# Adding the staged half to stored quarter tiles by accumulating transfers instead of on VectorE

**Trace summary.** One profiled execution on the slowest core, in us unless ns is written; L12 is line 12 of the kernel. 1 busy time (PEld: TensorE's weight loads), 2 busy tenths in 40 slices (PEclk: granted clock), 3 DMA queues, 4 the chain that ended last, 5 costly groups with the idle time before them and its releaser, 6 DMA issues.

```text
span 1299.7 us, 15462 instructions
## 1 busy us (share of the span) xinstructions
PE 1290.6 (99%) x5694; PEld 1065.5 (82%) x5694; DVE 957.0 (74%) x1033; ACT 459.0 (35%) x542; POOL 160.9 (12%) x277
## 2 busy tenths in 40 slices
PE   9999999999999999999999999999999999999998
PEld 7888888888888888888888888887888888888876
DVE  4547757456785686877578866769898887778998
ACT  3422222223234432232232443334443344443451
POOL 3001120111033210002101100111000110100021
PEclk9999999999999999999999999999999999999999
DMA  8886877669999865678978473572965987868477
GB/s 275 296 297 206 300 248 249 219 215 324 380 342 225 282 232 190 209 237 292 367 242 313 152 259 126 186 255 99 263 222 201 378 256 209 230 165 269 122 204 201
DMA packets 87837, 316.33 MB, mean 243 GB/s; under 512 B 15682, under 2 KB 15682, under 8 KB 81362
## 3 DMA queue, kind: packets, MB, share of 16 engines
q1 hardware_dynamic: 61298, 246.44, 54.7%
q0 software_dynamic: 26464, 68.90, 19.0%
HBM read 213.48 MB, written 102.83 MB: 243 GB/s over the span
## 4 chain that ended last, share of the span: by engine, by line
PE 90%; DVE 6%; issue 2%; DMA 1%; ACT 0%; POOLq 0%; DVEq 0%; POOL 0%; ACTq 0%
PE ps L1409 45%; PE ps L2586 35%; PE ps L1344 3%; PE ps L2535 2%; PE ps L1302 2%; DVE xq L2310 1%; PE ps L1323 1%; DVE b_lo L2329 1%; PE ps L2521 1%; DMA out_y<-stage_all 1%; DVE w_lo L2323 0%; DVE stage L2357 0%; DMA in_raw<-in_A 0%; DVE val L2441 0%; DVE uq L2354 0%
## 5 line engine op out<-in xcount | busy, mean ns | idle before, releaser
L1409 PE MATMUL ps<-b_hi,w_hi 128*128 128x512 f32 x880 | 342.6, 389 | 0.0
L1409 PE MATMUL ps<-b_hi,w_lo 128*128 128x512 f32 x880 | 342.4, 389 | 0.0
L1409 PE MATMUL ps<-b_lo,w_hi 128*128 128x512 f32 x880 | 342.3, 389 | 0.0
L2586 PE MATMUL ps<-b_lo,w_hi 128*128 128x512 f32 x784 | 259.3, 389 | 0.0
L2586 PE MATMUL ps<-b_hi,w_hi 128*128 128x512 f32 x784 | 257.7, 390 | 1.4 <-DVE stage L2357 1.2
L2586 PE MATMUL ps<-b_hi,w_lo 128*128 128x512 f32 x784 | 257.5, 389 | 0.0
L1409 PEld LDWEIGHTS ps<-b_hi,w_hi 128*128 128x128 f32 x880 | 165.2, 188 | 34.8 <-DVE w_lo L1008 0.5
L1409 PEld LDWEIGHTS ps<-b_hi,w_lo 128*128 128x128 f32 x880 | 165.2, 188 | 34.5
L1409 PEld LDWEIGHTS ps<-b_lo,w_hi 128*128 128x128 f32 x880 | 165.2, 188 | 34.3
L2156 ACT CAST w_hi<-wq 128x1024 fp32r<-128x1024 f32 x98 | 103.2, 1053 | 209.8 <-PE ps L2586 196.9
L2586 PEld LDWEIGHTS ps<-b_hi,w_hi 128*128 128x128 f32 x784 | 147.0, 188 | 33.5 <-DVE stage L2357 2.4
(11 more groups left out here) (199 smaller groups left out, 1291.1 us busy)
## 6 DMA issues: line engine op xcount, KB each, us to landing
wq<-w_ops SPq DMA_DIRECT2D x28, 1024.0 KB, 4.9
x_raw<-in_xT SPq DMA_DIRECT2D x55, 512.0 KB, 6.8
w_raw<-in_W SPq DMA_DIRECT2D x54, 512.0 KB, 6.7
xq<-in_xT SPq DMA_DIRECT2D x44, 512.0 KB, 6.0
out_y<-stage POOLq DMA_DIRECT2D x38, 512.0 KB, 5.8
w_sum<-x_raw SPq DMA_DIRECT2D x24, 512.0 KB, 7.8
out_y<-stage_all POOLq DMA_DIRECT2D x48, 256.0 KB, 6.5
wq<-w_sum SPq DMA_DIRECT2D x12, 1024.0 KB, 7.1
```

What stands on the lines that cost most here:

```text
L1409: last = pe.matmul(bank[:, :], w[n % 2][:, c, t * P:(t + 1) * P], x[:, 2 * j + c, :], start=(j == 0 and c == 0 and w is w_hi and x is b_hi ...
L2586: last = pe.matmul(out, w[:, h, c, col:col + P], b[:, 2 * (q % 2) + c // 2, c % 2, :], start=(po in (Q1, Q2, Q5, Q3) and i == 0), stop=(i ...
```

**Starting point.**

- median of 3 runs: 1302.94 us (1301.73 to 1303.19)
- the profiled execution: 1301.53 us, span 1299.7 us
- granted TensorE clock: 1.0
- TensorE matmul: 1290.6 us busy (99%), 5694 matmuls
- VectorE: 957.0 us (74%)
- ScalarE: 459.0 us (35%)
- GpSimd: 160.9 us (12%)
- HBM: 213.48 MB read, 102.83 MB written, 243 GB/s

**Task.**

```python
def reference(x, itok_B_3_7, itok_B_0_15, L0_cond_A, L0_cond_B, L1_cond_W, L1_cond_lora_A, L1_cond_lora_B):
    ...
        B_sel = B[adapter_ids]
        A_sel = A[adapter_ids]
        Bx = jnp.einsum('bni,bri->bnr', x, B_sel)
        out = jnp.einsum('bnr,bor->bno', Bx, A_sel)
        return out * SCALING
    ...
        base_out = jnp.einsum('bsi,io->bso', x, W)
        A = lora_A[adapter_indices]
        Bm = lora_B[adapter_indices]
        xr = jnp.einsum('bsi,bir->bsr', x, A)
        lora_out = jnp.einsum('bsr,bro->bso', xr, Bm)
        return base_out + lora_out * SCALING
    x = x + _L0_cond_ref(x, L0_cond_A, L0_cond_B, itok_B_3_7)
    x = x + _L1_cond_ref(x, itok_B_0_15, L1_cond_W, L1_cond_lora_A, L1_cond_lora_B)
    return x
```

**Modification.** There are four parts. (1) In M5 VectorE no longer adds stage to uq for C11, C22 and C12: GpSimd stores uq as soon as it is whole, and one unit later, when that store has landed, adds the staged tiles onto it by a second accumulating transfer. The staged tiles are then free for C22 only when these transfers of C11 have landed too. (2) Val keeps 96 rows: the last 32, the low part of the other layer, are set to zero once and no longer computed, so one subtraction is left. (3) VectorE's part of the split of the low-rank weights comes one unit later, where fin stood, and the difference T4 comes one unit later; (4) the two banks for the low-rank sums outside the products are taken in the other order.

```diff
@@ -23,6 +23,8 @@
 ALU = mybir.AluOpType
 
 P = 128
+
+KEPT = 96
 
 
 
@@ -910,7 +912,7 @@
                 act.wait_ge(tile_done, tile(b // 2 - 1, P5 if b % 2 else P4, 7) + 1)
             elif b == 1:
                 pass
-            act.copy(val[b % 2][:, :], j_ps[:, :]).then_inc(val_hi_done, 1)
+            act.copy(val[b % 2][:KEPT, :], j_ps[:KEPT, :]).then_inc(val_hi_done, 1)
 
         def p_copy(g):
             act.wait_ge(*unit_end(4 * g + 3))
@@ -1133,10 +1135,8 @@
         def val_split(b):
             dve.wait_ge(val_hi_done, b + 1)
             v = val[b % 2]
-            for c in (1, 3):
-                rows = slice(2 * R * c, 2 * R * (c + 1))
-                last = dve.tensor_tensor(v[rows, :], j_ps[rows, :], v[rows, :].bitcast(F32), ALU.subtract)
-            last.then_inc(val_ready, 1)
+            rows = slice(2 * R, 4 * R)
+            dve.tensor_tensor(v[rows, :], j_ps[rows, :], v[rows, :].bitcast(F32), ALU.subtract).then_inc(val_ready, 1)
 
         def p_add(a, g):
             dve.wait_ge(*unit_end(P_PRODUCTS[a] * UNITS + 4 * g + 3))
@@ -1196,6 +1196,8 @@
             dve.tensor_tensor(b_lo[:, c, :], x_raw[X11][:, c, :], b_hi[:, c, :].bitcast(F32), ALU.subtract
                               ).then_inc(x_ready if c else lo_half, 1)
 
+        for v in val:
+            dve.memset(v[KEPT:, :].bitcast(F32), 0.0)
         dve.wait_ge(eye_done, 2)
         eye_half(0)
         w_half(0)
@@ -1535,7 +1537,7 @@
             out.append(("t3", M1))
         if u == 1:
             out.append(("t2", mo))
-        if u == 2:
+        if u == 3:
             out.append(("t4", mo))
         return out
 
@@ -1608,7 +1610,7 @@
     lr_bank, lr_before, last_in = {}, {}, [None, None]
     for s, use in enumerate(lr_tiles):
         if use[2] != "bank":
-            bank = len(lr_bank) % 2 if use[0] >= unit(M5, 3) else 0
+            bank = (len(lr_bank) + 1) % 2 if use[0] >= unit(M5, 3) else 0
             lr_bank[s], lr_before[s] = bank, last_in[bank]
             last_in[bank] = s
     side_no = {s: i + 1 for i, s in enumerate(s for s, use in enumerate(lr_tiles) if use[2] in ("stage", "u2"))}
@@ -1655,9 +1657,6 @@
                 for h in range(2):
                     stage_uses.setdefault((GROUP[mo][c], h), []).append((mo, c))
     fin_no = {}
-    for n in range(LAST + 1):
-        if finish(n):
-            fin_no[finish(n)] = len(fin_no) + 1
     for t, _ in LAST_PARTS:
         fin_no[t] = len(fin_no) + 1
 
@@ -1814,7 +1813,8 @@
         i = uses.index((mo, c))
         if not i:
             return [(w_ready, F)] + first.region_free(2 * g + h)
-        return [(stage_stored[g][h], 16 * stage_stores(*uses[i - 1], h))]
+        stored = [(stage_stored[g][h], 16 * stage_stores(*uses[i - 1], h))]
+        return stored + ([(u_stored[uses[i - 1][1]], 16 * (3 + h))] if uses[i - 1][0] == M5 else [])
 
     def tmp_free(e):
 
@@ -1981,9 +1981,16 @@
 
         def store_fin(c, h):
 
-            pool.wait_ge(fin_done, fin_no[c, h])
+            pool.wait_ge(*quarter_done(M3, c, 2 * h + 1))
+            pool.wait_ge(*sides(M5, c, h, False))
             pool.dma_start(y_at(batch(1, c % 2), 4 * (c // 2) + 2 * h), uq[:, c, 2 * h:2 * h + 2, :]
                            ).then_inc(u_stored[c], 16)
+
+        def add_fin(c, h):
+
+            pool.wait_ge(u_stored[c], 16 * (2 * h + 1))
+            pool.dma_start(y_at(batch(1, c % 2), 4 * (c // 2) + 2 * h), stage[:, GROUP[M5][c], 2 * h:2 * h + 2, :],
+                           accum_op=ALU.add).then_inc(u_stored[c], 16)
 
         def store_fix(f):
 
@@ -2005,6 +2012,8 @@
                 load_in(5)
 
         def rest():
+            pool.wait_ge(tile_done, F)
+            pool.memset(val[KEPT:, :, :].bitcast(F32), 0.0).then_inc(zero_done, 1)
             for n in range(LAST + 2):
                 mo, u = at(n)
                 for f, use in enumerate(fix_plan):
@@ -2015,6 +2024,8 @@
                     if qpo == LAST_OF[c] and (count == 2 or t % 2):
                         if qmo in (M2, M7, M4):
                             store_stage(qmo, c, t // 2)
+                if finish(n - 1):
+                    add_fin(*finish(n - 1))
                 if finish(n):
                     store_stage(M5, *finish(n))
                     store_fin(*finish(n))
@@ -2137,7 +2148,7 @@
             for s in range(SLOTS):
                 sp.wait_ge(fix_stored[s], 16 * len(range(s, FIXES, SLOTS)))
             for c in range(4):
-                sp.wait_ge(u_stored[c], 16 * (2 * len(LAST_PARTS) if c == C21 else 2))
+                sp.wait_ge(u_stored[c], 16 * (2 * len(LAST_PARTS) if c == C21 else 4))
 
         return early, rest
 
@@ -2216,7 +2227,7 @@
         def val_split(i):
             act.wait_ge(join_done, JOINS + i + 1)
             act.wait_ge(tile_done, F)
-            act.copy(val[:, i, :], p_ps).then_inc(val_hi_done, 1)
+            act.copy(val[:KEPT, i, :], p_ps[:KEPT, :]).then_inc(val_hi_done, 1)
 
         def lr_copy(s):
 
@@ -2371,14 +2382,6 @@
                 target = uq[:, c, t, :]
             dve.tensor_tensor(target, lr_out(s), target, ALU.add).then_inc(lr_added, 1)
 
-        def fin(c, h):
-            pair = slice(2 * h, 2 * h + 2)
-            dve.wait_ge(*quarter_done(M5, c, 2 * h + 1))
-            dve.wait_ge(*quarter_done(M3, c, 2 * h + 1))
-            dve.wait_ge(*sides(M5, c, h, False))
-            dve.tensor_tensor(uq[:, c, pair, :], uq[:, c, pair, :], stage[:, GROUP[M5][c], pair, :], ALU.add
-                              ).then_inc(fin_done, 1)
-
         def add_last(t, count):
 
             h = t // 2
@@ -2436,10 +2439,10 @@
 
         def val_split(i):
             dve.wait_ge(val_hi_done, JOINS + i + 1)
-            for c in (1, 3):
-                rows = slice(2 * R * c, 2 * R * (c + 1))
-                last = dve.tensor_tensor(val[rows, i, :], p_ps[rows, :], val[rows, i, :].bitcast(F32), ALU.subtract)
-            last.then_inc(val_ready, 1)
+            rows = slice(2 * R, 4 * R)
+            dve.wait_ge(zero_done, 3)
+            dve.tensor_tensor(val[rows, i, :], p_ps[rows, :], val[rows, i, :].bitcast(F32), ALU.subtract
+                              ).then_inc(val_ready, 1)
 
         def j_base():
 
@@ -2484,8 +2487,8 @@
                         evict(q, t, count, c, begins)
                 for s in lr_to_read(n, 1, "stage", "u2"):
                     lr_add(s)
-                if finish(n):
-                    fin(*finish(n))
+                for i in lr_split_at.get(n - 1, []):
+                    lr_split(i)
                 for i in lr_split_at.get(n, []):
                     if i in less_no:
                         lr_less(i)
@@ -2496,8 +2499,6 @@
                     if key in ((M1, Q7), (M7, Q1), (M7, Q7)):
                         in_sum(*key)
                     in_split(*key)
-                for i in lr_split_at.get(n, []):
-                    lr_split(i)
                 if n in j_split_at:
                     j_split(j_split_at[n])
                 if n in lrv_at:
```

**Estimate beforehand.** The prediction took TensorE, busy for 99% of the span, to set the time. It summed 1302.9 - 1.2 (gain) + 4.3 (loss from waiting on transfers) = 1306.0 us, range 1301.5 to 1312.

**After the run.** The edit cost 2.0% of the run time.

The changed kernel takes 1328.6 us (median of five runs, 1328.12 to 1332.06) against 1303.02 us; the ratio is 1.0202, with a 95% interval of 1.0189 to 1.0215. The profiled execution took 1328.51 us with a span of 1326.6 us. TensorE has the same matmuls, but its share of the span falls from 99% to 97%.

What follows compares the result with a forecast made beforehand.

Steps and rivals of the forecast that it cites:

- The tail stays: At the end of the kernel: the last product part is still added and stored by the same steps; no size given.
- TensorE's wait for reused tiles: Before unit 7 in M5: the third quarter's first copies wait for the first quarter's transfers, delaying TensorE; 2 to 6 us lost.
- The 4.3 us of the sum: The loss entered in the forecast sum, where the wait on transfers before unit 7 was put at 2 to 6 us.
- The second held copy: Before unit 9: the second accumulating transfer, about 1262 us, holds ScalarE's third copy; taken as mostly hidden.
- The gain: In M5: six VectorE additions of 1.22 us go, shortening TensorE's waits there; at most 1.6 us, 1.2 in the sum.

**Why the prediction was wrong.**

The prediction said slower, 1306.0 us with a range of 1301.5 to 1312. The direction was right; the measured 1328.6 us lies far outside.

**The main cause: new transfers in a row, each waiting for a store to land.** For every half of a quarter of the output, GpSimd now stores the sum, waits until that store has landed, adds the staged half onto it by an accumulating transfer, and only then issues the next half's stores. In the last two quarters each wait is 4.4 to 9.6 us, and GpSimd's last issue came at 1318.16 us, 13 us after the last matmul had begun; in the kernel before it came at 1289.17, 6 us ahead of the last matmul. With this for the last two quarters alone, and VectorE's additions for the first, the kernel took 1318.6 us; with it for the first quarter alone, 1311.3 us; with none of it and all the rest of the change, 1301.9 us. So the row at the end costs 16.7 us of the 26.7, and the first quarter's part 9.5 us.

Three more runs split the same 26.7 us in another way. Separate semaphores for each half and kind of transfer gave 1328.2 us (0.4 us less, within the spread of the runs). With the six new transfers sent to unread memory without the wait it was 1313.8 us (14.4 us less), with these six as plain writes 1305.5 us (8.3 us less). The 3.6 us left down to 1301.9 us come with six more transfers and tiles that are free later; how they divide was not tried.

**"The tail stays": this step failed.** The prediction looked at the last product part, which VectorE adds and SyncE stores as before, and left out that GpSimd's stores of the two quarters ahead of it had become longer than TensorE's remaining work. The sum had no term for it. The rows for it were there: an accumulating store had taken 9.7 us to land in the kernel before, and in the changed program GpSimd waits for a plain store behind such transfers between each half and the next. Those landings took 9 to 11 us, and the row ran until 1318.16 us.

The Trainium skill's page "DMA: Bandwidth & Descriptors", section "Rules for kernel authors", says that an accumulating DMA reads its destination and writes it later, that another write to these bytes that lands in between is lost, and that one waits for the earlier DMA's semaphore. By that rule the wait cannot simply be left out of a right kernel; no run here tried it on the same bytes. Nor was the other way out tried: to issue the next half's stores ahead of the wait.

**TensorE's wait for reused tiles: right in mechanism, mis-sized.** The prediction had the third quarter's first copies held by the first quarter's transfers, and TensorE behind them by a copy and an addition. That is what the trace shows. It took the last of these landings at 6 to 10 us after issue, like that of the staged store in the kernel before, which had no accumulating transfer close ahead of it, and the loss as 2 to 6 us. The store landed after 14.8 us and TensorE waited 10.0 us. It had two accumulating transfers of 512 KB ahead of it in the queue, with two loads of 256 KB before them, and full DMA engines moved 212 GB/s with accumulating transfers under way against 400 GB/s with plain stores. The 4.3 us of the sum have no working of their own; the starts that the prediction gives, 1253.3 to 1257.5 against 1251.47, have their middle at 3.9 us.

**The second held copy: counted as mostly hidden, and hidden it was,** since all stood still for the first one already: in the changed kernel ScalarE's next copy, at 1264.64, waited 3.5 us for TensorE and not for a transfer. With separate semaphores the first copy came 6 us sooner and the later one waited 8.1 us, so that the waits of TensorE still summed to 7.0 us and the kernel took 1328.2 us.

**A term that was not in the sum: the clock.** After the 10 us of idling TensorE ran its next eight matmuls in 3.6 us instead of 1.8, at a granted clock of 0.50. Stretches of the changed kernel's trace (the last three numbers are granted clock, share of the DMA engines and GB/s):

```profile
1249.70:1259.60 9.90, 0.00 (x0) 0.00 (x0) 0.69 (x2) 1.41 (x3) 0.85 (x1) 0.70 0.66 213
1259.60:1263.00 3.40, 3.35 (x8) 2.67 (x9) 3.34 (x6) 1.56 (x2) 0.72 (x1) 0.50 1.00 153
```

The second row of TensorE there, in the timeline, where four matmuls take 1.07 us at the full clock:

```profile
1261.53 1.91 PE L2587 MATMUL ps<-b_hi,w_lo 128*128 128x512 f32 x4
```

**The gain: at most 1.6 us, and none of it shows in the time.** The prediction let VectorE's additions end in front of TensorE's two waits of 0.6 us. The link is looser than that. Before the first wait (1251.47) VectorE was busy without a break from the addition at 1245.89 on; between the addition at 1268.36 and the second wait (1276.39) it stood idle for 0.7 us, until ScalarE let it go on. With the additions back and the rest of the change in place the first wait was gone all the same, the second was 0.5 us, and 2.2 us of new waits stood in front of low-rank matmuls; the ratio to the kernel before was 0.9995 (0.9985 to 1.0004). What removing the additions alone would bring was not tried apart from the transfers.

**What to carry to other kernels.**

Moving an addition from a compute engine to an accumulating transfer trades 1.2 us of an engine with slack for a landing, about twice the DMA time of a plain write, and an order between two transfers on the same bytes. When an engine's program waits for a landing between issues, count its issues and landings as a path of its own to the end of the kernel, beside that of the busiest engine: TensorE at 99% set the time only until this path became longer. Read a landing not from a lone transfer but from what will be in the queue ahead of it.

**What the runs showed of the hardware.**

- Accumulating transfers moved their data at about half the rate of plain ones. In the changed kernel the DMA engines were full at 212 GB/s while two accumulating transfers from on-chip memory were under way; in the kernel before they were full at 400 GB/s with plain stores. The stretches, of the changed kernel:

```profile
1311.00:1315.00 4.00, 0.00 (x0) 0.00 (x0) 0.00 (x0) 0.00 (x0) 0.00 (x0) 0.50 1.07 212
```

  and of the kernel before:

```profile
1291.00:1295.00 4.00, 4.00 (x19) 3.22 (x18) 2.46 (x4) 0.00 (x0) 0.00 (x0) 1.00 1.01 400
```

  For 512 KB that is an estimate of 2.5 us against 1.3 us. Six new transfers at 1.2 us more are 7.2 us; making them plain gave 8.3 us.
- The granted clock fell to 0.50, the lower of its two levels (1.2 GHz), during a wait of 10 us; it was 0.50 over the next 3.4 us of work, 0.86 over the 3 us after that, and 1.00 from 1266 us on. The Trainium skill's page "TensorE: Matmul & The Clock Gate", Part 1, says that the throttled clock is the default and activity releases it; the trace agrees, and the cost here was 1.8 us.
- In the changed kernel GpSimd's last transfer landed 5.3 us after its issue at 1318.16, and the span ended 3.1 us later, at 1326.6. In the run with the last two quarters accumulating it landed 5.3 us after 1307.93, and the span ended 3.0 us later, at 1316.2. In the kernel before, where a store of SyncE came last, it landed 2.1 us after 1296.66, and the span ended 0.9 us later. The cause stays open.
